# Three phases of a decoder layer as one program: interleaved ends and starts, shared buffers, weights prepared earlier

**Trace summary.** One profiled execution on the slowest core, in us unless ns is written; L12 is line 12 of the kernel. 1 busy time (PEld: TensorE's weight loads), 2 busy tenths in 40 slices (PEclk: granted clock), 3 DMA queues, 4 the chain that ended last, 5 costly groups with the idle time before them and its releaser, 6 DMA issues. The chain is left out here.

```text
span 2778.1 us, 83071 instructions
## 1 busy us (share of the span) xinstructions
PE 2655.8 (96%) x31126; PEld 2188.6 (79%) x31126; DVE 1665.4 (60%) x3536; ACT 1455.2 (52%) x3827; POOL 1329.5 (48%) x1729
## 2 busy tenths in 40 slices
PE   7996999999999999997599999999999999999997
PEld 6785778888888888885488888888888888888885
DVE  4633444455445545543557777777777777777765
ACT  3332333433443344332476667667676767767672
POOL 3342111122112211211467777776777777776764
PEclk9998999999999999999799999999999999999998
DMA  4433212111211121111211110111111111111100
GB/s 147 122 105 109 70 63 71 65 60 62 74 60 60 66 70 60 60 61 55 79 31 61 50 49 34 56 52 48 48 34 60 48 48 48 41 52 48 48 24 31
DMA packets 88080, 169.06 MB, mean 61 GB/s; under 512 B 17680, under 2 KB 17680, under 8 KB 87472
## 3 DMA queue, kind: packets, MB, share of 16 engines
q1 hardware_dynamic: 87984, 167.76, 18.5%
HBM read 118.25 MB, written 49.48 MB: 60 GB/s over the span
## 5 line engine op out<-in xcount | busy, mean ns | idle before, releaser
L1283 ACT ACTIVATE stage<-b_heads,b_shift,b_q_inv 128x121 f32<-128x121 f32 x1024 | 450.8, 466 | 60.6 <-DVE b_shift L1463 60.6
L356 POOL TENSOR_TENSOR a_kv_prev<-a_kv_sum,a_own_head 128x132 f32<-128x132 f32 x128 | 54.7, 448 | 725.4 <-DVE a_kv_sum L474 536.0
L1164 POOL TENSOR_TENSOR stage<-stage,b_inv 128x484 f32<-128x484 f32 x256 | 267.4, 1054 | 277.4 <-DVE b_inv L1472 277.4
L1296 ACT ACTIVATE b_pt<-b_tr 121x512 f32<-121x512 f32 x256 | 139.5, 599 | 194.4 <-PE b_tr L1511 194.4
L190 PE MATMUL b_proj<-b_wq_hi,b_xt_hi 128*128 128x512 f32 x512 | 216.0, 422 | 12.6 <-DVE b_xt_lo L1446 12.6
L1283 ACT ACTIVATION_READ_ACCUMULATOR stage<-b_heads,b_shift,b_q_inv 128x1 f32 x1024 | 223.3, 218 | 0.0
L1182 POOL TENSOR_TENSOR b_q_inv<-b_q_sum,b_half 128x16 f32<-128x16 f32 x64 | 213.5, 3335 | 0.0
L190 PE MATMUL b_proj<-b_wo_hi,b_ot_hi 128*128 128x512 f32 x512 | 212.8, 416 | 0.0
L1458 DVE TENSOR_REDUCE b_top<-b_heads 128x4 f32<-128x484 f32 x256 | 168.4, 658 | 63.2 <-PE b_heads L1530 63.1
L480 DVE TENSOR_TENSOR a_phi_q<-a_pos,a_expo 128x512 f32<-128x512 f32 x64 | 44.3, 693 | 268.2 <-ACT a_expo L386 268.2
L190 PE MATMUL b_proj<-b_wq_lo,b_xt_hi 128*128 128x512 f32 x512 | 204.1, 399 | 0.0
(11 more groups left out here) (203 smaller groups left out, 7575.7 us busy)
## 6 DMA issues: line engine op xcount, KB each, us to landing
a_x_t<-in_x_cols SPq DMA_DIRECT2D x64, 256.0 KB, 2.6
a_x_in<-in_x SPq DMA_DIRECT2D x64, 256.0 KB, 2.9
a_x_res<-in_x SPq DMA_DIRECT2D x64, 256.0 KB, 2.6
x_scratch<-a_x_out SPq DMA_DIRECT2D x64, 256.0 KB, 2.0
b_x_in<-x_scratch SPq DMA_DIRECT2D x64, 256.0 KB, 2.6
b_x_res<-x_scratch SPq DMA_DIRECT2D x64, 256.0 KB, 2.8
out<-b_y_out SPq DMA_DIRECT2D x64, 256.0 KB, 2.0
keys_scratch<-c_kt SPq DMA_DIRECT2D x16, 488.0 KB, 6.2
```

What stands on the lines that cost most here:

```text
L1164: pool.tensor_tensor(prob[:, t.pair, slots, 0:KEYS], prob[:, t.pair, slots, 0:KEYS], inv[:, t.pair, slots].unsqueeze(2).broadcast_to([P, 4 ...
L1283: act.activation(prob[:, t.pair, n, 0:KEYS], heads.bank(t, f"sim{g}")[:, (n - 4 * g) * KPAD:(n - 4 * g) * KPAD + KEYS], ACT.Exp, bias=shif ...
L1296: act.activation(pt[0:KEYS, 4 * j:4 * j + 4], tr.bank(t, f"pt{j}")[0:KEYS, :].rearrange("p (h c) -> p h c", h=4), ACT.Copy).then_inc(pt_do ...
```

**Timings so far.**

- time, median of 3 runs: 2778.34 us
- the profiled execution: 2779.78 us, span 2778.1 us
- TensorE busy in the span: 2655.8 us (96%)
- VectorE, ScalarE, GpSimd busy: 1665.4, 1455.2, 1329.5 us
- context phase, about: 0 to 235 us
- linear attention phase, about: 235 to 1312 us
- cross attention phase, about: 1312 us to the end

**Task.**

```python
x = x + _L0_attn_ref(_layernorm(x, axis=-1), L0_attn_Wq, L0_attn_Wk, L0_attn_Wv, L0_attn_Wp, L0_attn_bp)
x = x + _L0_xattn_ref(_layernorm(x, axis=-1), ctx_1024, L0_xattn_g_norm, L0_xattn_null_kv, L0_xattn_Wq, L0_xattn_Wkv, L0_xattn_q_scale, L0_xattn_k_scale, L0_xattn_Wout, L0_xattn_g_out)
x = x + _L0_ffn_ref(_layernorm(x, axis=-1), L0_ffn_weight, L0_ffn_bias)
```

**Change tried.** All engine programs of the three phases are now one block. Each phase function returns a step function for each engine, and `program` calls them in a fixed order: the first steps of the next phase stand between the last steps of the one before. Semaphores of the neighbouring phase replace the end of a block where a bank or a buffer changes hands (8 banks are shared by all phases; so are x_in, the transposed tiles, identity and constants). To fit, some results are written in place: k_scaled in k_unit, squares in k_unit, neg in expo, x_bias in x_res. The feed-forward weight and the output weight are prepared in steps 1 to 11 of the linear attention; the query weight is loaded in steps 9 and 11 of it, scaled by g_in in place and split at the start of the cross attention, the low part on GpSimd instead of VectorE.

```diff
-def steps(eng, step, total, last_lag, per_turn=4):
-
-
-    for s in range(WARM):
+def unrolled(step, total, first, last, per_turn=4):
+
+    for s in range(first, last):
         step(Tile(None, s, total, per_turn))
...
+def program(eng, context, linear, cross, linear_turn=4):
+
+    c = context(eng)
+    unrolled(c, BATCH, 0, WARM)
+    turns(eng, c, BATCH)
+    a = linear(eng)
+    unrolled(a, NTILES, 0, 2, linear_turn)
+    unrolled(c, BATCH, BATCH, BATCH + 2)
+    unrolled(a, NTILES, 2, 3, linear_turn)
+    unrolled(c, BATCH, BATCH + 2, BATCH + 4)
+    unrolled(a, NTILES, 3, WARM, linear_turn)
+    turns(eng, a, NTILES, linear_turn)
+    unrolled(a, NTILES, NTILES, NTILES + 1, linear_turn)
+    b = cross(eng)
+    unrolled(a, NTILES, NTILES + 1, NTILES + 2, linear_turn)
+    for i in range(4):
+        unrolled(b, NTILES, i, i + 1)
+        unrolled(a, NTILES, NTILES + 2 + i, NTILES + 3 + i, linear_turn)
+    unrolled(b, NTILES, 4, WARM)
+    turns(eng, b, NTILES)
+    unrolled(b, NTILES, NTILES, NTILES + 8)
...
+            if s.base is None and s.off == 2:
+                dve.wait_ge(context["proj_full"], 4 * BATCH)
+                dve.wait_ge(wf_loaded, 16)
+                quantise_weight(0)
+                quantise_weight(1)
+            if s.base is None and s.off == 3:
+                for k in range(KT):
+                    dve.wait_ge(wf_hi_done, k + 1)
+                    dve.tensor_tensor(wf_lo[:, k], att_banks[k][:], wf_hi[:, k].bitcast(F32), ALU.subtract).then_inc(wf_lo_done, 1)
...
+        def query_weight_low():
+
+            for k in range(KT):
+                pool.wait_ge(wq_scaled, k + 1)
+                pool.wait_ge(wq_hi_done, k + 1)
+                pool.tensor_tensor(wq_lo[:, k], wq_raw(k), wq_hi[:, k].bitcast(F32), ALU.subtract).then_inc(wq_lo_done, 1)
...
+        def query_weight_high():
+
+            act.wait_ge(linear["proj_full"], linear["v_full"])
+            for k in range(KT):
+                act.wait_ge(wq_scaled, k + 1)
+                act.activation(wq_hi[:, k], wq_raw(k), ACT.Copy).then_inc(wq_hi_done, 1)
```

More of the change, by code:

```diff
@@ L191, in split_matmul @@
     return last
-def linear_attention_phase(nc, x, x_cols, w_hi, w_lo, bp, x1, next_w, stage):
-    x_tiles = x.rearrange("b (t p) e -> (b t) p e", p=P)
[L201 to L321, removed]
@@ new lines, in step @@
+        def step(s):
+            if s.base is None and s.off == 2:
+                constants()
+            t = s - LW
+            if t.exists():
+                pool.wait_ge(res_loaded[t.pair], t.halves(16, 16))
+                if not t.after(1):
+                    pool.wait_ge(consts_loaded, 16)
+                pool.tensor_tensor(x_res[:, t.pair], x_res[:, t.pair], bias[:], ALU.add).then_inc(x_bias_done, 1)
+            t = s - LC
+            if t.exists():
+                for j in range(2):
+                    pool.wait_ge(kv_sum_done, t.count(2, j + 1))
+                    pool.wait_ge(num_full, t.count(2, j + 1))
+                    pool.tensor_tensor(kv_prev[:, 2 * j:2 * j + 2].rearrange("p g (h c) -> p g h c", h=HP),
+                                       kv_sum[:, j].unsqueeze(2).broadcast_to([P, 2, HP, DV]),
+                                       own_head[:].unsqueeze(1).broadcast_to([P, 2, HP, DV]),
+                                       ALU.mult).then_inc(kv_prev_done, 1)
+            t = s
+            if t.exists():
+                p = t.pair
+                pool.wait_ge(moments_done, t.count(1, 1))
+                pool.tensor_tensor(var_eps[:, p], moments[:, p, 1:2], eps[:], ALU.add).then_inc(var_done, 1)
+                pool.wait_ge(var_done, t.count(1, 1))
+                if t.after(2):
+                    pool.wait_ge(v_done, t.count(1, -1))
+                pool.tensor_tensor(rstd[:, t.pair, 0:1], var_eps[:, p], half[:, 0:1], ALU.pow).then_inc(rstd_done, 1)
+                pool.wait_ge(rstd_done, t.count(1, 1))
+                pool.tensor_tensor(rstd[:, t.pair, 1:2], rstd[:, t.pair, 0:1], minus[:], ALU.mult).then_inc(neg_rstd_done, 1)
+            if s.base is None and 4 <= s.off <= 10:
+                for k in (s.off - 4,) if s.off < 10 else (6, 7):
+                    pool.wait_ge(wo_hi_done, k + 1)
+                    pool.tensor_tensor(wo_lo[:, k], wo_raw[k // 4][:, E * (k % 4):E * (k % 4) + E], wo_hi[:, k].bitcast(F32), ALU.subtract).then_inc(wo_lo_done, 1)
@@ new lines, in gpsimd, with scalar, phi_parts, step @@
+        return step
+    def scalar(act):
+        def phi_parts(t, j, name):
+            act.wait_ge(proj.full, proj.filled(t, name))
+            act.wait_ge(neg_rstd_done, t.count(1, 1))
+            if t.after(1):
+                act.wait_ge(phi_done, t.count(2, j - 1))
+            act.activation(expo[:, j], proj.bank(t, name)[:], ACT.Relu, scale=rstd[:, t.pair, 1:2]).then_inc(neg_done, 1)
+            act.activation(pos[:, j], proj.bank(t, name)[:], ACT.Relu, scale=rstd[:, t.pair, 0:1]).then_inc(pos_done, 1)
+            act.wait_ge(neg_done, t.count(2, j + 1))
+            act.activation(expo[:, j], expo[:, j], ACT.Exp, scale=-1.0).then_inc(expo_done, 1)
+        def step(s):
+            t = s - LX
+            if t.exists():
+                act.wait_ge(xt_loaded[t.pair], t.halves(16, 16))
+                if t.after(2):
+                    act.wait_ge(proj.full, proj.filled(t - 2, "v"))
+                act.activation(xt_hi[:, t.pair], x_t[:, t.pair], ACT.Copy).then_inc(xt_hi_done, 1)
+            t = s - LF
+            if t.exists():
+                act.wait_ge(tr.full, tr.filled(t, "phi_q"))
+                if t.after(2):
+                    act.wait_ge(num_full, t.count(2, -2))
+                act.activation(phi_qt[:, t.pair], tr.bank(t, "phi_q")[:].rearrange("p (g c) -> p g c", g=GROUPS), ACT.Copy).then_inc(phi_qt_done, 1)
+            t = s - LQ
+            if t.exists():
+                phi_parts(t, 0, "q")
+            t = s - LF
+            if t.exists():
+                if t.after(1):
+                    act.wait_ge(att_full, t.count(HG))
+                act.wait_ge(tr.full, tr.filled(t, "phi_k"))
+                act.activation(phi_kt[:], tr.bank(t, "phi_k")[:].rearrange("p (g c) -> p g c", g=GROUPS), ACT.Copy).then_inc(phi_kt_done, 1)
+            t = s - LQ
+            if t.exists():
+                phi_parts(t, 1, "k")
+            t = s - LY
+            if t.exists():
+                act.wait_ge(tr.full, tr.filled(t, "yt"))
+                if t.after(2):
+                    act.wait_ge(proj.full, proj.filled(t - 2, "out"))
+                act.activation(yt_hi[:, t.pair], tr.bank(t, "yt")[:].rearrange("p (k c) -> p k c", k=KT), ACT.Copy).then_inc(yt_hi_done, 1)
+            t = s - LQ
+            if t.exists():
+                act.wait_ge(proj.full, proj.filled(t, "v"))
+                own = v_own[:, t.pair].rearrange("p g h c -> p (g h) c")[:, :, 0:D1]
+                if not t.after(1):
+                    act.wait_ge(ones_done, 4)
+                if t.after(2):
+                    act.wait_ge(num_full, t.count(2, -2))
+                    act.wait_ge(kv_full, t.count(2, -2))
+                act.activation(own, proj.bank(t, "v")[:].rearrange("p (a c) -> p a c", c=D1), ACT.Copy, scale=rstd[:, t.pair, 0:1]).then_inc(v_done, 1)
+            if s.base is None and s.off == 3:
+                for stores in context["stored"] + context["v_stored"]:
+                    act.wait_ge(stores, 16 * BATCH // 2)
+                for k in range(KT):
+                    act.wait_ge(wf_t_full, k + 1)
+                    act.activation(wf_hi[:, k], att_banks[k][:], ACT.Copy).then_inc(wf_hi_done, 1)
+            if s.base is None and 4 <= s.off <= 10:
+                for k in (s.off - 4,) if s.off < 10 else (6, 7):
+                    act.wait_ge(wo_loaded[k // 4], 16)
+                    act.activation(wo_hi[:, k], wo_raw[k // 4][:, E * (k % 4):E * (k % 4) + E], ACT.Copy).then_inc(wo_hi_done, 1)
+        return step
@@ new lines, in step @@
+                    dve.tensor_copy(kt[:, t.pair, 4 * j:4 * j + 4],
+                                    tr.bank(t, f"kt{j}")[:].rearrange("p (i n) -> p i n", i=4)[:, :, 0:KPAD]).then_inc(kt_done, 1)
+            t = s
+            if t.exists() and t.after(1):
+                context_low(t)
+            t = s - LN
+            if t.exists():
+                p = t.pair
+                dve.wait_ge(inv_done, t.count(1, 1))
+                dve.tensor_tensor(k_unit[:, p].rearrange("p (h d) -> p h d", d=D2),
+                                  k_raw[:, p].rearrange("p (h d) -> p h d", d=D2),
+                                  k_inv[:, p].unsqueeze(2).broadcast_to([P, HEADS, D2]), ALU.mult).then_inc(unit_done, 1)
@@ new lines, in step, with tensor, first_projections, column_mean @@
+            if s.base is None and s.off - 4 in NEXT_LOADS:
+                i = NEXT_LOADS.index(s.off - 4)
+                dve.wait_ge(w_hi_done, KT + i + 1)
```

(198 more changed lines are left out.)

2062 lines of the change are left out of this document (935 added, 1127 removed).

**Predicted.** TensorE was taken to set the time. From 2778 us, 18 us at the first seam and 42 at the second came off, giving 2718; 6 us given back made 2724 us, between 2700 and 2752.

**Effect.** Faster: a run takes 1.5% less time than it did.

The changed kernel takes 2736.49 us (median of 4 runs, 2734.34 to 2738.47) against 2779.89 us beside it: ratio 0.9849, 95% interval 0.9837 to 0.9861, 43 us less. The profiled execution took 2735.56 us, its span is 2733.9 us.

A forecast was written before the change was run, and what follows sets the result against it.

The forecast's parts named there:

- TensorE is the bound, and the gain lies at the two seams: Whole kernel: TensorE, busy 2655.8 of 2778.1 us, sets the time; gains lie only where one phase drains and the next fills.
- Nothing changes inside the loops: Two long loops: TensorE hardly stops (875.84 of 880 us, 1333.83 of 1340), arithmetic is untouched, so no gain was counted.
- First seam: 18 us gained, 6 of 24 left: Between 210 and 250 us: 24 us lost; early loads and statistics win 18, feed-forward weight quantisation on VectorE leaves 6.
- Second seam: 42 us gained, because the drain of one pipeline fills the start of the other: Between 1280 and 1400 us: 67 us lost, 25 stay; overlap of drain and fill, with weights ready, wins 42.
- 8 us for GpSimd's subtraction of the query weight: Second seam: about 8 us stay lost while GpSimd subtracts the query weight and delays its neighbours.
- 6 us given back for waits between engines in a fixed order: Whole kernel: 6 us added to the summed 2718 us because engines now serve two phases in a fixed order.
- The strongest way to end slower, a longer steady step from working in place: One loop's 64 steps: 1.3 us more each from shared buffers is 83 us, about 2800 us; slower had chance 0.05.

**Why the prediction was right, and where its steps were not.**

Forecast were 2724 us between 2700 and 2752; 2736.49 us were measured. The direction and the range held, 13 us of the expected gain did not come, and the mechanism that was to bring most of it was not the one that did. That the time came so near is in part luck: 9 of the 43 us came from a loop for which nothing was forecast.

- *TensorE is the bound, and the gain lies at the two seams.* Right in the main: from GpSimd's state write for tile 60 to the cross attention's first dequantised tile the time fell from 180.1 to 151.9 us, and ahead of the first state write from 271.4 to 263.7. That is 36 of the 44 us between the traces, where all of it was expected. The cross attention after its fill did not change (1338.5 and 1339.4 us).
- *Nothing changes inside the loops.* A miss of 9 us in the kernel's favour: from the first state write to that of tile 60 the linear attention took 988.1 us before and 979.0 after. Its tiles take 16.13 us instead of 16.26, with the same instructions on TensorE, whose matmuls start closer to each other. With the phases strictly one after the other it took 978.7 us, so interleaving is not the cause; which part of the change is stays open.
- *First seam: 18 us gained, 6 of 24 left.* Mis-sized: 7.7 us came (5 to 8, by two other traces of kernels with the same programs up to there). That VectorE's quantisations cost something there was seen, but priced as work (12 us for four, which is what they take) and not by its place: two of them stand ahead of the copies that empty the old phase's banks, and TensorE waits 11.1 us for a bank. With them behind the copies the wait was 3.8 us and the kernel took 2731.32 us instead of 2736.49.
- *Second seam: 42 us gained, because the drain of one pipeline fills the start of the other.* This is the step that failed; the weights that stand ready were named in the same breath but given no price of their own. 28.2 us came, and not by the overlap: with the phases strictly one after the other and all else kept, that stretch took 150.1 us, no more than the 151.9 of the interleaved kernel, and the whole kernel 2743.79 us.
- *The main cause of the measured outcome* is what was done beside the interleaving: with the phases strictly one after the other the kernel took 2743.79 us beside 2778.01 before the change, so 34 of the 43 us stay, and the interleaving brought 9 (7 by the medians alone). Of the 34, 14 (12 by the medians, 17 by the traces) are the output and feed-forward weights, prepared early in the linear attention. With their preparation back in the cross attention's first steps, the sequential kernel took 2755.95 us and its second seam 173.3 us instead of 150.1. TensorE's way from the first query product to the first scores is 37.0 us before the change, 33.5 with late weights and 16.3 with early ones: quantisation, transposes and splits of a weight stood in front of the scores. In the first part they cost 4.7 us. The other 20 us are the rest of the change taken together: one program without a barrier between phases, shared buffers, results in place, the query weight loaded early and split by GpSimd. They are a remainder, which no run takes apart; in the traces a first wait of 12.6 us became 8.5 and 8.6 at the two seams, and 8.7 us lie in the faster linear loop. The parts were found by undoing one thing after another, and in another order they could come out otherwise.
- *8 us for GpSimd's subtraction of the query weight.* Near in size, with 9.33 us of work and a wait of 7.0 us on TensorE. But most of that wait was not due to the work itself: with the bias addition of the old phase moved ahead of it, the wait was 1.9 us and the kernel took 2731.73 us, 4.8 less.
- *6 us given back for waits between engines in a fixed order.* The right idea, mis-sized. Three such places (the quantisations, the bias addition, a load behind the wait for the last store) together cost 15.0 us by the medians, 11.2 against the kernel before measured beside each: without them the kernel took 2721.48 us. That is near the 2718 us that the prediction's sum gave ahead of that correction, though by other terms.
- *The strongest way to end slower, a longer steady step from working in place.* It did not show: both loops are as fast as before or faster.

**What to carry to other kernels.**

Before interleaving two phases, look at what the new phase's first steps must prepare: moving weight work into a phase whose engines have slack, off the way to the first product that needs it, gave some 14 us here and the overlap as first written some 9. Overlap pays when the order is right: with three small things moved, 20 us separated it from the sequential kernel. Where engines take steps of two phases in one fixed order, every step is a promise to the others; go through each engine's list at the seam and put the small instruction that frees a bank, completes a store or loads the next tile ahead of the long one that nobody waits for yet. Price such a seam by one kernel in which the phases simply follow each other; it tells the overlap's share from that of everything that came with it.

**What the hardware showed beside it.**

One slowdown in the old order of the weights was not foreseen. Before the change, VectorE and GpSimd side by side:

```profile
1325.62 4.69 DVE L1405 TENSOR_SCALAR b_xn<-b_x_in,b_moments,b_rstd 128x512 f32<-128x512 f32 x1 [2.64 <-POOL b_rstd L1127]
```

```profile
1325.54 4.50 POOL L1155 TENSOR_TENSOR b_wo_lo<-b_pt,b_wo_hi 128x2048 fp32r<-128x2048 f32 x1
```

The same instruction takes 0.55 us for the tile before it. Here it starts 0.08 us after GpSimd's subtraction and ends 0.27 us after it. It came back with the late weights, on a tile and on a row of 16 numbers that takes 0.17 us elsewhere:

```profile
1320.57 4.74 DVE L1377 TENSOR_SCALAR x_t<-x_in,b_moments,b_rstd 128x512 f32<-128x512 f32 x1 [7.88 <-POOL b_rstd L1144]
...
1336.06 4.29 DVE L217 TENSOR_SCALAR b_f_scale<-b_f_scale 128x16 f32<-128x16 f32 x1
```

```profile
1320.49 4.54 POOL L1174 TENSOR_TENSOR wo_lo<-b_pt,wo_hi 128x2048 fp32r<-128x2048 f32 x1
...
1335.73 4.59 POOL L1174 TENSOR_TENSOR wo_lo<-stage,wo_hi 128x2048 fp32r<-128x2048 f32 x1 [5.96 <-ACT wo_hi L1307]
```

The Trainium skill, SBUF — State Buffer, "SBUF: two separate sides", says that VectorE and GpSimd share a pair of ports by an exclusive lock held for a whole instruction, and that beside a GpSimd instruction a VectorE instruction in a 2-port mode "fully blocks". The traces agree as far as they go: all three start 0.08 to 0.33 us after GpSimd's instruction and end 0.03 to 0.28 us after it; which mode they ran in they do not show. So with late weights the two long subtractions cost VectorE some 4 us each ahead of the first scores. Before the change the first one did so too; during the second VectorE idled, waiting 7.85 us for a row scale (b_rstd) that GpSimd makes behind it. Early weights, cut into eight pieces in the linear attention, took this away; what it was worth was not measured by itself.

The clock follows the holes. From 1280 to 1400 us the mean granted clock was 0.76 before; from 1260 to 1380 us it is 0.86 in the changed kernel, and 0.91 from 1255 to 1375 us with the three moves. From 220 to 240 us before the change TensorE was busy for 4.3 of 20 us and the records show 0.50, the lower level of 1.2 GHz; its first full matmuls behind that idle time, from 238.24 us on, take 0.63 us instead of the 0.39 or 0.40 at the higher level.
